# Layernorm and attention kernel on one core: where the token loads are issued, and how the first block is normalised

**Profile.** One profiled execution on the slowest core, in us unless ns is written; L12 is line 12 of the kernel. 1 busy time (PEld: TensorE's weight loads), 2 busy tenths in 40 slices (PEclk: granted clock), 3 DMA queues, 4 the chain that ended last, 5 costly groups with the idle time before them and its releaser, 6 DMA issues. The chain is left out here.

```text
span 3129.0 us, 84109 instructions
## 1 busy us (share of the span) xinstructions
PE 2888.5 (92%) x34400; PEld 1341.2 (43%) x34400; DVE 2269.3 (73%) x5449; ACT 1726.7 (55%) x3092; POOL 1312.0 (42%) x1211
## 2 busy tenths in 40 slices
PE   4499999899996999999999999999999999679999
PEld 3254445444541444444444444444444444234334
DVE  8576656766647888888988988888888888044443
ACT  3222222222210888988898889888988888611100
POOL 1011111101110666866786677667766866600000
PEclk7599999999995999999999999999999999889999
DMA  6212222222214145334534443444345333567764
GB/s 242 78 41 92 84 90 63 73 80 90 68 46 130 37 96 122 80 83 96 111 79 96 96 95 85 95 106 91 72 96 122 79 81 67 111 210 232 229 217 169
DMA packets 187397, 330.61 MB, mean 106 GB/s; under 512 B 71936, under 2 KB 116992, under 8 KB 174464
## 3 DMA queue, kind: packets, MB, share of 16 engines
q1 hardware_dynamic: 168576, 207.67, 22.0%
q0 software_dynamic: 13824, 100.67, 16.1%
q10 hardware_dynamic: 4608, 16.78, 1.4%
HBM read 143.13 MB, written 80.22 MB: 71 GB/s over the span
## 5 line engine op out<-in xcount | busy, mean ns | idle before, releaser
L925 ACT ACTIVATE prob<-p_sc,exp_scale 128x512 f32<-128x512 f32 (+3 forms) x2560 | 1391.4, 633 | 266.5 <-PE p_sc L1035 254.0
L961 DVE TENSOR_REDUCE mpart<-p_max 128x1 f32<-128x512 f32 x1536 | 957.8, 681 | 106.5 <-PE p_max L1022 101.8
L1022 PE MATMUL p_max<-ks,qs 96*32 96x512 f16 (+3 forms) x10240 | 856.5, 358 | 35.7 <-DMA qs<-q_pairs 20.5
L1035 PE MATMUL p_sc<-qs,ks 98*32 98x512 f16 (+3 forms) x10240 | 844.5, 349 | 9.2 <-ACT prob L925 7.1
L1050 PE MATMUL p_val<-prob,vs 128*32 128x512 f32 (+3 forms) x5120 | 584.3, 529 | 4.5 <-POOL prob L871 3.3
L964 DVE CUSTOM_DVE_ANT_0 p_max<-p_max,future 128x128 f32<-128x128 f32 (+3 forms) x1024 | 478.7, 514 | 94.8 <-PE p_max L1022 92.1
L892 POOL TENSOR_TENSOR total<-prob 128x512 f32<-128x512 f32 x384 | 479.1, 1281 | 131.2 <-ACT prob L925 127.9
L892 POOL TENSOR_TENSOR psum<-prob 128x512 f32<-128x512 f32 x384 | 493.0, 1424 | 40.7 <-DMA total<-psum 26.5
L1022 PEld LDWEIGHTS p_max<-ks,qs 96*32 96x32 f16 x10240 | 283.8, 96 | 495.7 <-DVE mpart L961 233.3
L1035 PEld LDWEIGHTS p_sc<-qs,ks 98*32 98x32 f16 x10240 | 284.3, 95 | 409.5 <-ACT prob L925 257.7
L585 PE MATMUL acc<-xt,w_qkv 128*128 128x512 f16 x1920 | 437.2, 385 | 1.2 <-ACT xt L515 1.2
(11 more groups left out here) (87 smaller groups left out, 1946.9 us busy)
## 6 DMA issues: line engine op xcount, KB each, us to landing
total<-psum POOLq DMA_DIRECT2D x96, 1024.0 KB, 7.6
qs<-q_pairs SPq DMA_DIRECT2D x192, 128.0 KB, 4.0
xin<-in_x SPq DMA_DIRECT2D x32, 512.0 KB, 5.7
q_pairs<-pair SPq DMA_DIRECT2D x64, 256.0 KB, 2.6
gate<-gout SPq DMA_DIRECT2D x64, 256.0 KB, 2.2
contexts<-craw SPq DMA_DIRECT2D x64, 256.0 KB, 2.2
inv_in<-sum_inverses SPq DMA_DIRECT2D x64, 256.0 KB
craw_in<-contexts SPq DMA_DIRECT2D x64, 256.0 KB
```

Of the source, the lines that this page charges most:

```text
L925: nc.scalar.activation(prob[:, step % P_GEN, h, o:TB], p_sc[n % S_BANKS][:, o:TB], ACT.Exp, scale=c["exp_scale"][:, 0:1]).then_inc(exp_don ...
L961: nc.vector.reduce_max(into, bank[:, 0:TB], AX.X).then_inc(max_taken, 1)
L1022: ins = nc.tensor.matmul(p_max[n % M_BANKS][w:w + DH, 0:width], qs[u][0:KD, qb, h, t * P + w:t * P + w + DH], ks[u][0:KD, cb * TB:cb * TB ...
L1035: ins = nc.tensor.matmul(p_sc[n % S_BANKS][w:w + DH, o:TB], ks[u][0:KS, kt * P + w:kt * P + w + DH], qs[u][0:KS, qb, h, o:TB], start=True, ...
```

**Old kernel.**

| what | value |
|---|---|
| time, median of 3 runs | 3132.78 us (3129.94 to 3132.94) |
| the profiled execution: time, span | 3130.74 us, 3129.0 us |
| TensorE busy over the span | 2888.5 us (92%) |
| stretch 97 to 138 us: TensorE busy, granted clock | 7.46 us of 41, 0.50 |
| stretch 138 to 240 us: TensorE busy, granted clock | 101.77 us of 102, 0.97 |
| stretch 240 to 340 us: TensorE busy | 94.12 us of 100 |
| small links of a tile's Newton chain on VectorE (`rstd`, `newton`) | 0.15 to 0.22 us each |
| normalising, high part, rest part of one tile | 0.81, 1.06, 1.23 us |
| data moved in the first of 40 slices of the span | 242 GB/s |
| one `xin` load (512 KB), issue to landing, 85 to 330 us | 4.9 us median |
| last product of phase B, first product of phase C | ends at 2722.56 us, begins at 2740.04 us |
| stretch 2900 to 3000 us (phase C): TensorE busy, DMA share, GB/s | 93.21 us of 100, 0.71, 229 |
| phase C: TensorE `out_acc` busy, idle just before it | 347.9 us, 53.4 us |
| chain of waits from 2690 us on | 30.1% in SyncE's issues of the `craw_in` load (L1111), 24.0% in `out_acc` |

**Task.**

```python
# x: (2, 2048, 1024) f32; E = 1024, H = 32 heads, HKV = 8, DH = 32
xn = (x - mean(x)) / sqrt(var(x) + 1e-5)
q, k, v = xn @ Wq.T, xn @ Wk.T, xn @ Wv.T          # then rope on q and k
scores = q k^T / sqrt(DH), causal
s = (softmax(scores) @ v).reshape(b, t, E) @ Wo.T
g = silu(xn @ (qw * sw).T + bias)                  # qw: int32 in -128..127
out = x + s * g
```

**Modification.**

- The separate block for bias and scales is gone: `sw` is loaded and the scales are made at the end of the preparation; the bias is loaded within phase A.
- The four tiles of the first block go through one chain of Newton steps on 128x4 tiles, in place in `xin`; their f16 parts are staged in the unused half of `xt`, one place for each tile.
- In phase A the loads of block n+2 are issued in the course of block n, each after the rest part of the tile that held the buffer; those of block 1 are issued ahead of the first block's turn.
- In phase C the loads of `x` and `g` move from SyncE's queue to ScalarE's, those of the first block ahead of ScalarE's first unit, those of each later one behind the store of the tile before.

```diff
+            sp.dma_start(c["swt"][:, :], sw).then_inc(small_in, 16)
...
+            dve.wait_ge(small_in, 16)
+            nc.vector.memset(c["ones"][:, :], 1.0).then_inc(scales, 1)
+
+            nc.vector.scalar_tensor_tensor(out=c["gate_scale"][:, :], in0=inv[:, 4:5], scalar=1.0 / X_UP,
+                                           in1=c["swt"][:, :], op0=ALU.mult, op1=ALU.mult).then_inc(scales, 1)
+
+            nc.vector.scalar_tensor_tensor(out=c["exp_scale"][:, :], in0=inv[:, 0:1],
+                                           scalar=float(DH ** -0.5 / (X_UP * Q_DOWN) ** 2), in1=inv[:, 1:2],
+                                           op0=ALU.mult, op1=ALU.mult).then_inc(scales, 1)
+
+            nc.vector.scalar_tensor_tensor(out=c["out_scale"][:, :], in0=inv[:, 2:3], scalar=1.0 / (X_UP * V_DOWN),
+                                           in1=inv[:, 3:4], op0=ALU.mult, op1=ALU.mult).then_inc(scales, 1)
+            dve.wait_ge(scales, 4)
 
...
+        def first_part(part, t):
+
+            return xt[:, 1, part, 2 * t:2 * t + 2, :].rearrange("p k c -> p (k c)")
+
...
             load_tables(0, 0)
+            sp.dma_start(c["bias"][:, :], bias).then_inc(bias_in, 16)
+            for t in range(TT):
+                sp.wait_ge(rest_done, t + 1)
+                load_x(1, t)
 
             def body(i, u, last):
                 nb = 2 * i + u
                 if not last:
-                    for t in range(TT):
-                        sp.wait_ge(rest_done, nb * TT + t + 1)
-                        sp.sem_inc(passed, 1)
-                        load_x(nb + 1, t)
-
                     sp.wait_ge(pair_done, nb * QK + 1)
                     sp.sem_inc(passed, 1)
                     load_tables(nb + 1, 1 - u)
                 for s in steps(last):
                     kind, k = s
+                    if kind == "turn" and not isinstance(i, int):
+
+                        sp.wait_ge(rest_done, (nb + 1) * TT + k + 1)
+                        sp.sem_inc(passed, 1)
+                        load_x(nb + 2, k)
                     if kind == "qk":
                         n = u * QK + k
...
+            def first_block():
+
+                for t in range(TT):
+                    dve.wait_ge(x_in[t], 16)
+                    for half in range(2):
+                        ins = nc.vector.bn_stats(stats4[:, t, half, :], xin[:, t, half * TB:(half + 1) * TB])
+                ch.link(ins)
+                for t in range(TT):
+                    ins = nc.vector.bn_aggr(mv4[:, t, :], stats4[:, t, :, :])
+                ch.link(ins)
+                var = mv4[:, :, 1]
+                ch.link(nc.vector.tensor_scalar(var, var, EPS, None, ALU.add))
+                ch.link(nc.vector.tensor_scalar(rstd4[:, :].bitcast(I32), var.bitcast(I32), -0.5, float(0x5F3759DF),
+                                                ALU.mult, ALU.add))
+                for step in range(NEWTON):
+                    ch.link(nc.vector.tensor_tensor(newton4[:, :], rstd4[:, :], var, ALU.mult))
+                    ch.link(nc.vector.tensor_tensor(newton4[:, :], newton4[:, :], rstd4[:, :], ALU.mult))
+                    ch.link(nc.vector.tensor_scalar(newton4[:, :], newton4[:, :], -0.5, 1.5, ALU.mult, ALU.add))
+                    ch.link(nc.vector.scalar_tensor_tensor(out=rstd4[:, :], in0=rstd4[:, :],
+                                                           scalar=X_UP if step == NEWTON - 1 else 1.0,
+                                                           in1=newton4[:, :], op0=ALU.mult, op1=ALU.mult))
+
+                def norm(t):
+                    nc.vector.tensor_scalar(xin[:, t, :], xin[:, t, :], mv4[:, t, 0:1], rstd4[:, t:t + 1], ALU.subtract,
+                                            ALU.mult).then_inc(ln_done, 1)
+
+                def rest(t):
+                    dve.wait_ge(ln_done, t + 1)
+                    dve.wait_ge(high_done, t + 1)
+                    nc.vector.tensor_tensor(first_part(1, t), xin[:, t, :], first_part(0, t),
+                                            ALU.subtract).then_inc(rest_done, 1)
+
+                norm(0)
+                norm(1)
+                rest(0)
+                norm(2)
+                rest(1)
+                turn_step(0, 0, 0)
+                norm(3)
+                rest(2)
+                turn_step(0, 0, 1)
+                rest(3)
+                turn_step(0, 0, 2)
+                turn_step(0, 0, 3)
+
+            first_block()
             FIRST_LINKS = ch.n
...
+            def first_high(t):
+                act.wait_ge(ln_done, t + 1)
+                nc.scalar.activation(first_part(0, t), xin[:, t, :], ACT.Copy).then_inc(high_done, 1)
+
+            first_high(0)
+            first_high(1)
+            turn_step(0, 0, 0)
+            first_high(2)
+            turn_step(0, 0, 1)
+            first_high(3)
+            turn_step(0, 0, 2)
+            turn_step(0, 0, 3)
 
...
-            def turn_step(nb, u, t):
+            def turn_step(nb, u, t, parts=(xhigh[:, :], xrest[:, :])):
                 pe.wait_ge(high_done, nb * TT + t + 1)
                 pe.wait_ge(rest_done, nb * TT + t + 1)
                 pe.wait_ge(high_out, nb * TT + t)
                 pe.wait_ge(rest_out, nb * TT + t)
-                for half, src in enumerate((xhigh, xrest)):
+                for half, src in enumerate(parts):
                     for k in range(KC):
                         last = nc.tensor.transpose(tp[half][:, k, :], src[:, k * P:(k + 1) * P], c["ident16"][:, :])
                 last.then_inc(turn_done, 1)
 
-            for kind, t in A_FIRST:
-                if kind == "turn":
-                    turn_step(0, 0, t)
+            for t in range(TT):
+                turn_step(0, 0, t, (first_part(0, t), first_part(1, t)))
 
...
                 load_unit(0, g)
-            for nb in range(NBLK):
-                for t in range(TT):
-                    wait(sp, res_done, (nb - 1) * TT + t + 1)
-                    rows = slice(nb * TB + t * P, nb * TB + (t + 1) * P)
-                    sp.dma_start(xin[:, t, :], x[rows, :]).then_inc(xg_in[t], 16)
-                    sp.dma_start(gin[:, t, :], g_dram[rows, :]).then_inc(xg_in[t], 16)
-                    if nb + 1 < NBLK:
-                        for g in range(2 * t, 2 * t + 2):
-                            load_unit(nb + 1, g)
+            for nb in range(1, NBLK):
+                for g in range(HKV):
+                    load_unit(nb, g)
 
...
+            def load_rows(nb, t):
+                rows = slice(nb * TB + t * P, nb * TB + (t + 1) * P)
+                act.dma_start(gin[:, t, :], g_dram[rows, :]).then_inc(xg_in[t], 16)
+                act.dma_start(xin[:, t, :], x[rows, :]).then_inc(xg_in[t], 16)
+
+            for t in range(TT):
+                load_rows(0, t)
             for g in range(HKV):
                 high_unit(0, g)
             for nb in range(NBLK):
                 for t in range(TT):
                     act.wait_ge(res_done, nb * TT + t + 1)
                     act.dma_start(out[nb * TB + t * P:nb * TB + (t + 1) * P, :], res[:, t, :]).then_inc(stored[t], 16)
+                    if nb + 1 < NBLK:
+                        load_rows(nb + 1, t)
                     if nb + 1 < NBLK:
                         for g in range(2 * t, 2 * t + 2):
                             high_unit(nb + 1, g)
...
-            small_in, scales = sem("small_in"), sem("scales")
-            with nc.Block() as block:
-
-                @block.sync
-                def _(sp):
-                    sp.dma_start(c["bias"][:, :], bias).then_inc(small_in, 16)
-                    sp.dma_start(swt[:, :], sw).then_inc(small_in, 16)
-
```

More of the change, by code:

```diff
@@ L116, in _, with prepare_weights @@
             pool.wait_ge(ready, n + 1)
-def prepare_weights(nc, c, matrices, unit, inv, wo_pairs):
+def prepare_weights(nc, c, matrices, unit, inv, wo_pairs, sw):
     tiles = [(m, r) for m, (w, _, _, _) in enumerate(matrices) for r in range(w.shape[0] // P)]
@@ L144, in prepare_weights @@
         wo_stored = sem("wo_stored")
+        small_in, scales = sem("small_in"), sem("scales")
         block = stack.enter_context(nc.Block())
@@ L274 @@
 A_STEPS = [s for g, step in enumerate(A_GROUPS) for s in ((AROUND[g], step) if g in AROUND else (step,))]
-A_FIRST = [(kind, t) for t in range(TT) for kind in ("ln", "split", "turn")]
 GROUPS = QK + TT + 2 * TT
@@ L278, with phase_a @@
 QS, VS, ZS = 4, 2, 4
-def phase_a(nc, c, x, tables, q_dram, k_dram, v_dram, g_dram):
+def phase_a(nc, c, x, bias, tables, q_dram, k_dram, v_dram, g_dram):
     wt, wf = c["w_qkv"], c["w_gate"]
@@ L294, in phase_a @@
         newton = sb("newton", [P, 1], F32)
+        stats4 = sb("stats4", [P, TT, 2, 6], F32)
+        mv4 = sb("mv4", [P, TT, 2], F32)
+        rstd4, newton4 = sb("rstd4", [P, TT], F32), sb("newton4", [P, TT], F32)
         cs = sb("cs", [P, 2, 2, TB], F32)
@@ L311, in phase_a @@
         pair_done = sem("pair_done")
```

(13 more changed lines are left out.)

**Effect.** The kernel now needs 2.5% less time.

| | before | after |
|---|---|---|
| median of 4 runs | 3131.36 us (3129.89 to 3132.94) | 3051.27 us (3050.34 to 3053.16) |
| ratio, 95% interval | | 0.9745 [0.9728, 0.9762] |
| span of the profiled execution | 3129.0 us | 3050.3 us |
| TensorE busy over the span | 2888.5 us | 2872.4 us |

The kernel is 80.1 us faster by the medians and 78.7 us by the spans. The span can be cut at four instructions of TensorE that both kernels have: the first product of phase A (138.23 and 118.15 us), the end of its last (936.75 and 864.41), the end of phase B's last product (2722.56 and 2651.86), and the end.

What follows compares the result with a forecast made beforehand. TensorE was taken to set the pace wherever it has data, so the gain had to come from three places where it stands still: 38.6 + 16.5 + 10 = 65 us, giving 3068 us, between 3052 and 3086.

Steps and rivals of the forecast that it cites:

- the forecast gain of 65 us: Whole kernel: 38.6 us between phase A's blocks, 16.5 at the front and 10 net in phase C.
- the front: Start to phase A's first product: earlier load and one shared chain bring it near 120.5 us instead of 137, 16.5 less.
- phase C: Last phase: with x and g on another queue, units arrive earlier and most waits go; net 10 us less.
- All 38.6 us go: Between phase A's blocks: tokens loaded a block earlier remove TensorE's six waits before the first transposes, 38.6 us.
- given back at the start: Phase C's first block: 4 MB of x and g compete with its units, costing up to 10 us.
- the chain of waits: Phase C: the chain lies in SyncE's queue; about 14 us idle between the first eight units, 22 later.
- The strongest case against the forecast: Phase C: DMA engines limit transfers, ScalarE blocked issuing; over 60 us lost, 3140 us; slower by over 0.2%: chance 0.02.

Runs made afterwards that it cites:

- the filler: Changed kernel, early loads kept, with 14 repeated normalisations on VectorE ahead of the first tile's in each of the seven later blocks of phase A: 3116.01 us.

**Why the prediction came out as it did.**

The prediction was 3068 us with a range of 3052 to 3086. The direction was right, and of the forecast gain of 65 us there came 80.1. At 3051.27 us the time lies just outside the range, on the fast side. Of the 13.6 us by which the trace shows more than the sum, 13.7 lie in phase A's products and 3.6 in the front; phase C gave 2.0 less than forecast, and phase B took 1.6.

**The main cause is that TensorE no longer stands still between the blocks of phase A, because each block's tokens are in place when VectorE comes to them.** With the token loads alone put back at the start of each block the kernel took 3104.07 us, 52.8 us more than the changed kernel's 3051.27: two thirds of the gain.

**"All 38.6 us go" is the term that was mis-sized.** I had said that six waits of TensorE between the blocks of phase A, 38.6 us, would vanish, and put their worth at just that. The mechanism was right, all six waits went. But a wait was priced at its idle time alone, and it also lowered TensorE's clock: behind each wait the profile shows a granted clock of 0.50 (1.2 GHz), eight transposes take 1.01 us instead of 0.61, and in all 1.4 to 2.5 us more pass until the next transposes. The six waits cost 38.6 us of idle time, 11.4 us of half clock and 1 us of lost overlap, some 51 us. That it is the standing still, and not the transfers that happened to land then, is shown by a kernel in which the tokens were early and VectorE was kept busy about 12 us ahead of each later block's first tile: seven waits of 48.4 us in sum, 15.5 us of half clock behind them, and 3116.01 us, 64.7 more than the changed kernel. There the clock was at 0.50 before the wait's end, in 1.70 us in which the DMA engines moved nothing. The trace before already held the sign: in the stretches of 100 us with a wait the granted clock was 0.97, in that from 840 to 940 us, which held none of the six, 1.00; and of TensorE's two durations for eight transposes, 0.61 and 1.01 us, the slower one stood behind every wait.

**The front was put 3.6 us too low.** I expected 16.5 us less until the first product, and the trace shows 20.1 (138.23 to 118.15 us). I had the load issued 4 us earlier, one shared chain of 19 links of about 0.2 us for all four tiles, and 3.3 us for each tile behind it; the load is issued 3.6 us earlier, the chain takes 4.1 us, and the tiles follow at 3.18 us. I put the landing of the four tiles at about 11 us after the first issue; with their statistics they took 9.5, and 2.1 MB at the 242 GB/s that I named is 8.7. The terms that I named (the issue at 88.3 us, 11, 3.8 and four times 3.3) come to 116.3 us and not to the 120.5 of the forecast; the other 4 us had no source. I also put the old first product at 137 us, and it lay at 138.23. No run isolated this part. All four kernels of the experiments keep the new front, and their first product came at 116.7 to 117.8 us.

**Phase C came out near the sum (8.0 us for 10), in part by luck.** I had expected most of the 36 us in which TensorE waited for its units after the first one to go, and up to 10 us to be given back at the start, because 4 MB of `x` and `g` compete there with the first units. The start gave back 12.1 us. Of the waits behind it 14.1 us went (35.9 to 21.8 us), less than half. Another 6.1 us came from the products themselves (347.9 to 341.8 us busy, at a granted clock of 0.93 before and 0.96 after), the same price of waiting that the sum lacked in phase A. With all loads back on SyncE's queue the kernel took 3062.74 us, 11.5 more, of which 9.2 lie in phase C. That run puts back both the queue and the order of the loads; but in the old order SyncE's issues follow one another without a wait for a free buffer but one, of 4.8 us. So the waits between the blocks came from SyncE standing in one issue after the other, as the chain of waits had shown. What makes one issue long stays open. The strongest case against the forecast, that the DMA engines were the limit and that ScalarE would be blocked in its own issues, did not come about: the engines moved 229 GB/s before and 242 after, and of ScalarE's load issues none took over 1.2 us. At the start it is the other way round: there the two queues' transfers compete for the DMA engines. When the first block's `x` and `g` were loaded behind its units instead of ahead of them, the first product came 11.8 us sooner, and the second block gave it back; the kernel took 3052.79 us, no less than the changed kernel. The Trainium skill ("DMA: Bandwidth & Descriptors", section "Queues, rings and completion order") states that each DMA engine takes turns between the queues that hold work for it; the late units beside the busy second queue agree with that.

**Phase B**, which the diff doesn't touch, took 1.6 us longer in the profiled execution. Why is open; it is 0.1% of the stretch.

**What to carry to other kernels.**

A wait of TensorE in the midst of dense work costs more than the profile's idle column says: add what the instructions behind it lose at half clock, by comparing them with the same instructions elsewhere in the same trace. In phase A that was a third on top, and in phase C 6 us of the gain were of this kind, behind waits of 2 to 4 us. If one engine issues loads and stores in program order, look whether a load is issued behind stores that it has nothing to do with, and issue it when its buffer comes free. Here loads on a second queue took waits out in the steady state, where one engine's issues had set the pace; at the start of the phase, where both queues' transfers competed, putting some loads behind others only moved the wait.

**What the runs showed that I had not expected.**

- Waits of 5.7 to 8.1 us of TensorE were followed by 1.4 to 2.5 us of extra time in the kernel before, and waits of 4.7 to 8.7 us by 1.5 to 2.9 us in the kernel with the late VectorE. The extra did not grow with the wait: the wait of 8.11 us was followed by the smallest extra of its kernel, 1.40 us, and the one of 5.91 us by the largest, 2.52 us.
- Waits of about 2 us in the products of phase C could go either way. In the kernel with the first rows behind the units, a wait of 2.17 us in the midst of dense work was followed by 192 products in 43.56 us instead of 41.86; with all loads on SyncE's queue, 189 products behind a wait of 2.18 us took 41.16 us, at a granted clock of 1.00.
- Issuing one 256 KB load of `craw_in` took SyncE 0.47 or 0.48 us for the first three of phase C in the kernel before and 2.57 to 3.69 us for the next five. Later ones took up to 6.73 us there, and one took 11.73 us when 4 MB had just been issued on the other queue.
- The profile put all of TensorE's waits between blocks down to "issue", though in each of the thirteen (six before the change, seven with the filler) the transposes began 0.10 us after VectorE's rest part had ended (243.74 and 243.84 us in one of them).
